# Spectral application in three uncut groups per set instead of eight pieces between the products

### What does this kernel compute?

```python
# u: (b, sl, d), phi: (L, K), Mpp and Mpm: (K, d, e)
Vf = jnp.fft.rfft(phi, n=n, axis=0)
Uf_p = jnp.fft.rfft(u, n=n, axis=1)
U_plus = jnp.fft.irfft(Vf[None, :, :, None] * Uf_p[:, :, None, :], n=n, axis=1)[:, :sl]
# U_minus: the same of u * sgn, times sgn
out = jnp.einsum('btkd,k,kde->bte', U_plus, s, Mpp)
out = out + jnp.einsum('btkd,k,kde->bte', U_minus, s, Mpm)
# layer 0: x + L1-distance conv; t + spectral part + lagged products of u
# layer 1: x + 3x3 conv; t + mixture of experts
```

### Which lines change?

The table of pieces now holds, for each bank, its real and its imaginary half, both uncut, at the same step: bank 0 after step 6, bank 1 after step 16, bank 2 after step 26, and the single quad of bank 3 (chunks of 13 quads) after step 32. The result copies follow these steps. The matmuls, the banks and the waits are otherwise as they were.

```diff
--- before.py
+++ after.py
@@ -898,6 +898,7 @@
     NQ = C // EQ
     GB = 4
     SETS = 2 * CHUNKS
+    BANK_STEPS = 6, 16, 26, NQ
     with ExitStack() as ctx:
         m = Mem(nc, ctx, "bm")
         gf = [m.sb("gf0", [128, 2 * FMAX, C])[:], gf1]
@@ -911,20 +912,9 @@
         y_out = [m.sem(f"y_out{y}") for y in range(YB)]
         block = ctx.enter_context(nc.Block())
 
-        SPLIT = (1, 3)
-
         def pieces(n):
 
-            out = []
-            for y, quads in banks_of(n):
-                for ri in range(2):
-                    if quads < GROUPS:
-                        out.append((y, quads, ri, slice(0, C), NQ))
-                        continue
-                    parts = 2 if 2 * y + ri in SPLIT else 1
-                    for h in range(parts):
-                        out.append((y, quads, ri, slice(h * 512 // parts, (h + 1) * 512 // parts), GB * (len(out) + 1)))
-            return out
+            return [(y, quads, ri, slice(0, 512) if quads == GROUPS else slice(0, C), BANK_STEPS[y]) for y, quads in banks_of(n) for ri in range(2)]
 
         def by_column(odd, nf):
 
```

### What does the profiler show before the change?

The page is one execution under the profiler, slowest core; times in us unless marked ns, Lnnn a source line. Parts: engine busy times, 40 slices in busy tenths (PEclk is TensorE's granted clock), DMA queues, the critical chain, the costliest instruction groups (busy, mean ns, idle before and its releaser), DMA issues. The chain is left out here.

```text
span 1131.1 us, 28619 instructions; the slowest of 8 cores (1127.5 to 1131.1 us)
## 1 busy us (share of the span) xinstructions
PE 1076.3 (95%) x12865; PEld 584.4 (52%) x12865; DVE 908.9 (80%) x1127; ACT 873.5 (77%) x834; POOL 24.4 (2%) x220
## 2 busy tenths in 40 slices
PE   6998989999998999999999999988999999989896
PEld 4544647554543436545545545555555555545542
DVE  6999999999999999999999999956766666603311
ACT  5999999999999999999999999945656555500210
POOL 2000000000000000000000000010000000200010
PEclk8998999999999999999999999998999999989998
DMA  6001300400310095000000000033011101269996
GB/s 174 2 23 45 82 2 1 104 2 2 62 43 1 21 197 113 2 1 2 2 2 2 2 2 1 2 94 131 5 32 33 53 11 49 53 168 342 349 299 208
DMA packets 28324, 76.82 MB, mean 68 GB/s; under 512 B 4192, under 2 KB 14402, under 8 KB 26202
## 3 DMA queue, kind: packets, MB, share of 16 engines
q1 hardware_dynamic: 27066, 73.07, 22.7%
q0 software_dynamic: 704, 1.21, 0.4%
q10 hardware_dynamic: 432, 0.70, 0.2%
HBM read 65.52 MB, written 9.44 MB: 66 GB/s over the span
## 5 line engine op out<-in xcount | busy, mean ns | idle before, releaser
L655 PE MATMUL a_acc<-a_diff,a_selectors 128*32 128x378 f32 (+3 forms) x8704 | 697.2, 481 | 20.1 <-ACT a_diff L431 13.6
L431 ACT ACTIVATE a_diff<-a_z,a_neg 128x1512 f32<-128x1512 f32 (+2 forms) x486 | 701.4, 1563 | 9.5 <-PE a_acc L655 5.1
L655 PEld LDWEIGHTS a_acc<-a_diff,a_selectors 128*32 128x32 f32 x8704 | 366.6, 111 | 348.4 <-issue 208.7
L565 DVE TENSOR_SCALAR a_diff<-a_z,a_w 128x1458 f32<-128x1458 f32 (+2 forms) x538 | 498.8, 993 | 8.2 <-PE a_acc L655 6.9
L987 PEld LDWEIGHTS bm_gp<-h_hats,k_mat 128*128 128x128 bf16 x2048 | 94.3, 98 | 78.7 <-ACT h_gf L1080 37.5
L987 PE MATMUL bm_gp<-h_hats,k_mat 128*128 128x96 bf16 (+1 forms) x2048 | 113.2, 208 | 3.8 <-PEq L673 3.7
L577 DVE SCALAR_TENSOR_TENSOR a_diff<-a_z,a_w,a_diff 128x1512 f32<-128x1512 f32 x64 | 114.6, 1791 | 1.1
L1080 ACT ACTIVATE bm_gf<-bm_gp 128x384 f32<-128x384 f32 (+1 forms) x128 | 58.2, 496 | 45.2 <-PE bm_gp L987 44.9
L1048 DVE COPY bm_gf<-bm_gp 128x384 f32<-128x384 f32 (+1 forms) x128 | 67.2, 562 | 32.0 <-PE bm_gp L987 31.4
L1048 DVE COPY h_gf<-bm_gp 128x384 f32<-128x384 f32 (+1 forms) x128 | 66.5, 561 | 32.8 <-PE bm_gp L987 32.6
L1080 ACT ACTIVATE h_gf<-bm_gp 128x384 f32<-128x384 f32 (+1 forms) x128 | 56.7, 495 | 37.1 <-PE bm_gp L987 37.0
(11 more groups left out here) (226 smaller groups left out, 437.3 us busy)
## 6 DMA issues: line engine op xcount, KB each, us to landing
k_w1a<-in_w SPq DMA_DIRECT2D x10, 2048.0 KB, 21.9
k_mat<-in_mat SPq DMA_DIRECT2D x4, 2048.0 KB, 15.6
k_mat<-scratch_mat_parts SPq DMA_DIRECT2D x16, 512.0 KB, 20.0
k_mat<-in_w SPq DMA_DIRECT2D x4, 2048.0 KB, 44.9
scratch_mat_parts<-k_mat SPq DMA_DIRECT2D x4, 768.0 KB, 7.0
scratch_utab<-h_gf SPq DMA_DIRECT2D x5, 576.0 KB, 6.4
bm_uc<-scratch_utab SPq DMA_DIRECT2D x5, 576.0 KB, 4.2
k_mat<-in_idft SPq DMA_DIRECT2D x2, 1274.0 KB
```

Of the source, the lines that this page charges most:

```text
L431: act.activation(placed(n, g, t), image(t), ACT.Relu, bias=neg[:, t.j, t.tap, g:g + 1]).then_inc(act_tile, 1)
L565: dve.tensor_scalar(placed(n, g, t), image(t), scalar, None, ALU.max).then_inc(dve_tile, 1)
L655: mm = pe.matmul(to, selectors[:, t.j * PER_GROUP:(t.j + 1) * PER_GROUP], at, start=(n == 0), stop=(n == STEPS - 1), skip_group_check=True)
```

### How fast was the old version?

| what | value |
|---|---|
| time, median of 3 runs | 1133.84 us (1133.36 to 1134.2) |
| the profiled execution | 1132.97 us, span of its slowest core 1131.1 us |
| spans of the 8 cores | 1127.5 to 1131.1 us |
| PE busy | 1076.3 us, 95% |
| DVE busy | 908.9 us, 80% |
| ACT busy | 873.5 us, 77% |
| products (L987) | 2048 matmuls |
| application (L1016) | 1088 matmul records |

### What was expected?

TensorE was taken as the limit of the pipelined spectral stage; per pair of sets, 1.3 us gained against 4.1 us lost gave +21 us, shaded to +19 us: 1153 us, range 1143 to 1162.

### What happened to the run time?

New time over old: 1.0245, so slower.

| | before | after |
|---|---|---|
| median | 1133.6 us (1133.16 to 1134.2, 4 runs) | 1163.76 us (1153.79 to 1164.51, 4 runs) |
| ratio | | 1.0245 (95% interval 1.019 to 1.0301) |
| the profiled execution, its slowest core's span | 1132.97 us, 1131.1 us | 1153.79 us, 1152.0 us |
| 15 sets, from the first application to that of set 15, core 1 | 192.74 us | 212.66 us |
| two sets of 12 quads, bank 0 of an even set to the next such | 25.11 us | 27.88 us |

Slower: the interval lies wholly above 1, though its lower end is only 1.9%.

The account below looks back on a forecast made before the run.

Parts of the forecast that it names:

- TensorE bounds the stretch before: Pipelined spectral stage, 15 of 16 sets: TensorE never idles; the products' banks are emptied in the shadow of the application pieces.
- each piece costs 0.14 us of its own: Application pieces on TensorE: 512 columns take 1.00 us, 256 take 0.57 us, so each piece costs about 0.14 us itself.
- 0.65 us a set: Gain on TensorE from two cuts and three joints less: at most 0.7 us, counted as 0.65, 9.8 us over 15 sets.
- 0.4, 0.4 and 0.55 us: New TensorE waiting in a set's three product runs, as VectorE needs 0.51 us for every second step against 0.40 us.
- about 0.8, 1.0 and 0.9 us: Waits in an odd set's three runs, each beginning with a result copy (0.68 us on VectorE) ahead of the evictions.
- The sum: A pair of sets gains 1.3 us and loses about 4.1 us: net +2.8 us, 7.5 times, +21 us.
- The 19 us: Total growth forecast for the kernel, shaded from +21 us as the result copies may overlap better.
- The strongest other way: Evictions keep closer to TensorE, waits stay near 0.3 us a run, gain wins in part: about 1130 us; faster 0.08.

Follow-up runs that it names:

- run 10: Not a follow-up run: part of "products run 10 and 12 steps in a row", the changed kernel's product steps between bursts; ten took 2.44 us in even sets.

### Why was the prediction right in kind and sum, and low against the median?

In this stage TensorE makes the matrices of one set in 32 product steps and, in pieces between the steps, applies those of the set before; 16 sets follow each other, even and odd ones in turn, two a pair. The main cause: the grouping lets products run 10 and 12 steps in a row over four PSUM banks, and the engines that empty the banks (the evictions) are slower than TensorE fills them: 0.51 us for every second step on VectorE, against about 0.40 us on TensorE. In the stretch of 15 sets, the time from the first application to that of the last set, this costs more than the fewer and joined pieces win. Read on cores that had the full clock through it, the stretch took 192.74 us before and 212.66 us after. In the changed kernel, with the result copies (the copies of finished banks of the application out of PSUM, in the queues of the evicting engines) moved behind the last eviction of a run, it took 206.11 us, so their place costs 6.6 us. With each eviction also cut to half its data it took 187.77 us, so their duration costs 18.3 us. The kernel before with the same halved evictions took 192.69 us, so there joining and uncutting give back 4.9 us. That 6.6 + 18.3 - 4.9 makes 20.0 us, the difference of 19.9 us, follows from taking the differences in a row; the test in it is the last one, that halving the evictions changed the kernel before by 0.05 us and the grouped one by 18.3 us. Taken in the other order the shares are nearly the same, 18.9 us for the evictions and 6.0 us for the copies.

Point by point:

- That TensorE bounds the stretch before, with the evictions in the pieces' shadow: right. Halving every eviction there from the third set on changed nothing, 25.11 us a pair of sets with or without.
- That each piece costs 0.14 us of its own and that 0.65 us a set are to be won: right in size for what it counts. Two halves in one burst took 1.86 us against 2.00 us for two pieces, three bursts 5.57 us against 6.28 us for eight pieces, 0.70 us a set. But the 0.79 us that it takes for four product steps holds about 0.08 us of changing over to the piece: in a long run the first four steps went through in 0.71 us. Five such changes less a set are another gain of 0.4 us, and the waits, reckoned against 0.79 us, are too small by as much. The two errors cancel in the sum.
- That runs of 10, 10 and 12 steps would wait 0.4, 0.4 and 0.55 us in an even set: right by that reckoning, 0.47, 0.47 and 0.60 us. The opening run of the kernel before, which waited 0.16 us in every four steps, had shown this pace already. What the prediction did not name is that the first wait comes at the fifth step, and for ScalarE: 0.21 us in every long run read.
- That a result copy ahead of a run's evictions, as it comes in odd sets, lifts the waits to about 0.8, 1.0 and 0.9 us in an odd set: 0.66, 1.00 and 0.93 us. The copy in fact stands behind the first eviction of the run. The first wait was put too high; that copy is on ScalarE, where it takes 0.59 us and not the 0.68 us of VectorE that the prediction used, and which of the two differences makes it smaller was not tested.
- The sum: +2.8 us a pair of sets was forecast, 27.88 - 25.11 = 2.77 us measured for sets of 12 quads. The 19 us, shaded down from 21 because the copies might overlap better, made 1153 us; the undisturbed executions took 1153.2 to 1154.4 us. That close a hit is in part luck: the copies did better by 0.1 us a pair, but the stretch grew by 19.9 us and not 21 also because pairs with sets of 13 quads lost only 2.56 us and because the stretch ends on an even set without its odd one, which lost only 1.0 us.
- The step that failed is one that the prediction did not have: that an execution of either kernel can run with cores at a lower clock. Three of the four that were timed did, on two cores each, at 1163 to 1165 us, and the median of 1163.76 us lies 1.8 us above the upper end of the range, 1162 us. Run again in another session, the same kernel took 1154.35 us in the median of six.
- The strongest other way, that the waits stay near 0.3 us a run, did not come about. It takes both halved evictions and moved result copies to bring all waits down to 0.07 us against the old pace, and only then was the grouped schedule faster than the one before it (24.18 against 25.11 us a pair), on evictions that leave half of the work out.

Before the change a run was as long as there are banks: four steps, all banks filled, then a piece of 0.57 to 1.00 us in which they empty. With the six halves left uncut and single, and only two of the six runs of a set stretched to eight steps, 15 sets took 204.97 us, 12.2 us more than before: long runs do it without any grouping, though about half of the 12.2 us comes from the result copies that fall into them (13.87 us for an odd set, 12.95 us for an even one). The Trainium skill's page "Perfetto Trace Analysis", section "Matmuls", says that independent matmul groups should rotate through different PSUM banks, so that the emptying of one overlaps the matmuls of the next. By that, the trace agrees for the first four steps of every run, and shows where it ends with four banks: from the fifth step on the rotation itself waits, and settles at 0.51 us for two steps.

### What carries over to other kernels?

Where a fast producer fills a few buffers and slower engines empty them, spread the producer's other work so that no run is longer than the buffers, even if each interruption costs something (here about 0.2 us: 0.14 us for the piece and 0.08 us for the change to it). Here runs of four steps over four banks waited for nothing and runs of 8, 10 and 12 did; 5 to 7 steps, and more banks, were not tried. An average hides it: VectorE was busy in 119.5 of 178.0 us of this stretch before, and still the evictions set the pace within every long run. Ask of each instruction in the emptying engine's queue whether it stands ahead of a buffer that the producer is about to need: a result copy of 0.6 to 0.7 us among the evictions of a long run cost 0.2 to 0.5 us, and behind the last eviction the same copy was free. The pace of a run without interruptions, often to be found in the kernel's own opening, gives the price of a long run before it is built.

### What did the runs show of the hardware that was not expected?

In an execution of the kernel with the result copies moved, the granted clock of two neighbouring cores, 2 and 3, fell to 0.81, a value between its two levels of 1.2 and 2.4 GHz, for some 150 us, from about 770 to 925 us, just when the spectral stage ran. The six others had 1.00 from 800 to 900 us and 0.98 to 0.99 over the whole span. Stretches of it, first core 3, then core 4 (us, busy times by engine, granted clock, DMA):

```profile
830.00:870.00 40.00, 40.00 (x476) 21.47 (x475) 23.11 (x45) 21.10 (x47) 0.00 (x0) 0.81 0.13 37
870.00:910.00 40.00, 40.00 (x473) 21.45 (x470) 23.12 (x45) 21.59 (x46) 0.00 (x0) 0.81 0.08 24
930.00:970.00 40.00, 39.14 (x532) 21.39 (x533) 24.73 (x50) 22.37 (x49) 0.00 (x0) 1.00 0.08 23
```

```profile
830.00:870.00 40.00, 39.30 (x528) 21.54 (x524) 25.17 (x49) 23.37 (x51) 0.00 (x0) 1.00 0.12 37
870.00:910.00 40.00, 39.34 (x528) 22.17 (x528) 26.41 (x50) 24.01 (x51) 0.00 (x0) 1.00 0.12 33
```

It is not tied to the change. In the schedule of before, with evictions cut to half their data, core 1 showed the same (stretches of core 1):

```profile
820.00:860.00 40.00, 40.00 (x534) 21.37 (x531) 16.37 (x46) 15.58 (x46) 0.00 (x0) 0.81 0.11 30
860.00:900.00 40.00, 40.00 (x518) 20.67 (x516) 16.05 (x45) 15.00 (x45) 0.00 (x0) 0.81 0.10 33
940.00:980.00 40.00, 40.00 (x615) 22.00 (x612) 18.05 (x52) 17.77 (x53) 0.00 (x0) 1.00 0.14 40
```

and of the untouched kernel before, run again in the two later sessions, five executions of 17 took 1147.5 to 1149.2 us and 11 of 19 took 1146.8 to 1153.2 us; none of the first four did. In each of these 16 the cores that were longer had a mean granted clock of 0.95 to 0.97 and the rest 0.98 to 0.99. The low clock always struck cores 0 and 1, 2 and 3, 4 and 5 or 6 and 7 together, never one of a pair alone, mostly one pair and sometimes two or three. Eight executions, of four of the kernels, were far longer still (1188.7 to 1260.7 us), with all of cores 0 to 3 at a mean of 0.84 to 0.94; no trace shows one of them. What brings either on stays open.

It costs the two schedules differently. The stretch of 15 sets grew from 192.69 us on core 3 to 211.05 us on core 1 in the schedule of before (both with halved evictions), but from 206.11 us on core 4 to 219.22 us on core 3 in the grouped one with its result copies moved. At 0.81 four product steps take 0.89 instead of 0.79 us and a single piece 1.20 instead of 1.00 us, as core 1 of the schedule of before shows:

```profile
851.96 0.96 PE L987 MATMUL bm_gp<-h_hats,k_mat 128*128 128x96 bf16 x16
852.85 1.26 PE L1016 MATMUL bm_yp<-h_gf,bm_uc 128*32 128x512 f32 x8
854.05 0.96 PE L987 MATMUL bm_gp<-h_hats,k_mat 128*128 128x96 bf16 x16
```

The ten-step run of the grouped schedule grows only from 2.44 to 861.48 - 858.93 = 2.55 us there, since VectorE and ScalarE, not TensorE, set its pace:

```profile
858.93 2.61 PE L978 MATMUL bm_gp<-h_hats,k_mat 128*128 128x96 bf16 x40
861.48 0.73 PE L1007 MATMUL bm_yp<-bm_gf,bm_uc 128*32 128x512 f32 x4
```

The Trainium skill's page "TensorE: Matmul & The Clock Gate", section "Seeing it yourself", tells of a current limiter that takes a whole die to 13/16 of the clock. 13/16 is the 0.81 of these rows, and in seven executions both pairs of a die had the low mean clock. But in all four traces that show it one pair had it alone: the two other cores of its die, at the same work, kept 1.00 from 800 to 900 us. By the measurement a pair alone can be held, and in the trace of the kernel before all eight cores went through the stage at 1.00.
